# FiLM with tokens on partitions, h moved by DMA transposes, and queries and values taking turns

## The diff under test

FiLM's two rows of a unit (scale and shift, 512 numbers each, with the norm's own scale and bias folded in) are computed once with the batch on 16 partitions, stored to an internal DRAM tensor, and loaded for every unit to all 128 partitions by a broadcast load of 4 KB per partition (`gb`). VectorE applies norm and FiLM straight from PSUM with two passes; the norm on ScalarE, TensorE's transposes of y and the FiLM step on ScalarE are gone. The variance's epsilon is added by GpSimd instead of VectorE. h is split in halves and brought into the stationary layout by four DMA transposes per unit. The second bank of y no longer passes through a transpose bank, so y and the outputs use banks 6, 7, 5, 3. Queries and values take turns in TensorE's order, and the orders of ScalarE, VectorE, GpSimd and the SyncE queue are rearranged. The last unit's output is computed as the others' are. In the set-up the FiLM rows are made by passes over 512-wide rows on 16 partitions.

```diff
-LAST = (0, 1, 2, 7)
+PLAIN = ("k0", "k1", "k2", "k3", "q0", "q1", "q2", "q3", "v0", "v1", "v2", "v3")
+MIXED = ("k0", "k1", "k2", "k3", "q0", "v0", "q1", "v1", "q2", "v2", "q3", "v3")
+YBANK = (6, 7, 5, 3)
...
+        gb = sb("gb", [P, 2, D], F32)
+        hhl = sb("hhl", [P, 2, 2, D], F16)
+        film_d = nc.dram_tensor("film_rows", (2, B, 2 * D), F32, kind="Internal").ap()
+        def bank(order, kind, i):
+            return PROJ + order.index(f"{kind}{i}") % 3
...
         @block.sync
+            def h_move(v, t):
+                ...
+                sp.wait_ge(pool_hlo, n0)
+                if reused(v, 1):
+                    sp.wait_ge(pe_o, n1)
+                sp.dma_start_transpose(hT[:, :, :, P * t:P * t + P].rearrange("p a k n -> p (a k) n"),
+                                       hhl[:, t % 2].rearrange("p a n -> p (a n)")).then_inc(s_ht[t], 16)
+            def load_film_rows(v, L, b):
+                ...
+                    sp.wait_ge(dve_fb, n)
+                sp.dma_start(gb[:, :, :].rearrange("p a n -> p (a n)"), film_d[L][bass.ds(b, 1), :].to_broadcast((P, 2 * D))).then_inc(s_gb, 16)
...
+                query_move(u, 0)
                 key_move(u, 0)
-                query_move(u, 0)
-                key_move(u, 1)
+                h_move(v, 0)
+                load_film_rows(u, *rows)
                 query_move(u, 1)
+                h_move(v, 1)
                 if x:
                     load_x(*x)
+                h_move(v, 2)
+                key_move(u, 1)
+                h_move(v, 3)
+                query_move(u, 2)
                 key_move(u, 2)
-                query_move(u, 2)
+                query_move(u, 3)
                 key_move(u, 3)
-                query_move(u, 3)
...
+            sp.wait_ge(s_fst, 16)
+            film_vectors(1)
             load_weight(WK)
...
         @block.gpsimd
+                def h_lo(t):
+                    pool.wait_ge(act_hhi, 4 * v + t + 1)
+                    tt(hhl[:, t % 2, LO, :], yh[:, t, :], hhl[:, t % 2, HI, :], ALU.subtract).then_inc(pool_hlo, 1)
                 def y_std(t):
+                    tt(yvar[:, t:t + 1], ymv[:, t, 1:2], c1(Bu[0], EPSY), ALU.add).then_inc(pool_yvar, 1)
                     tt(yr_std[:, t:t + 1], yvar[:, t:t + 1], mhalf[:, 0:1], ALU.pow).then_inc(pool_ystd, 1)
-                    pool.tensor_scalar(ynb[:, t:t + 1], ymv[:, t, 0:1], yr_std[:, t:t + 1], -1.0, ALU.mult, ALU.mult).then_inc(pool_ynb, 1)
...
         @block.scalar
-                def y_norm(t):
-                    nc.scalar.activation(yh[:, t, :], ps[:, TAIL + (1 + t) % 3, :], ACT.Identity, bias=ynb[:, t:t + 1],
-                                         scale=yr_std[:, t:t + 1]).then_inc(act_yh, 1)
-                def film_in(c):
-                    nc.scalar.activation(zc(c), ps[:, TR + c % 2, :], ACT.Identity, bias=ghs[:, 4 + c:5 + c],
-                                         scale=ghs[:, c:c + 1]).then_inc(act_z, 1)
...
         @block.vector
-                    ts(yvar[:, t:t + 1], ymv[:, t, 1:2], c1(Bu[0], EPSY), None, ALU.add).then_inc(dve_yvar, 1)
+                def film_a(t):
+                    ...
+                    stt(yh[:, t, :], ps[:, YBANK[t], :], ymv[:, t, 0:1], gb[:, 0, :], ALU.subtract, ALU.mult).then_inc(dve_fa, 1)
+                def film_b(t):
+                    ...
+                    stt(yh[:, t, :], yh[:, t, :], yr_std[:, t:t + 1], gb[:, 1, :], ALU.mult, ALU.add).then_inc(dve_fb, 1)
...
         @block.tensor
-                def y_transpose(c):
-                    for t in range(NT):
-                        last = nc.tensor.transpose(ps[:, TR + c % 2, P * t:P * t + P], yh[:, t, P * c:P * c + P], ident[:, :])
+                def free(kind, i):
+                    p = order.index(f"{kind}{i}")
+                    if p >= 3:
+                        last, n = order[p - 3], 4 * u
+                    elif Bu:
+                        last, n = before[p + 9], 4 * v
+                    done = {"k": dve_kmax, "q": dve_q, "v": dve_vlo}[last[0]]
+                    pe.wait_ge(done, n + int(last[1]) + 1)
                 def output(t):
+                    pe.wait_ge(s_ht[t], 16 * (v + 1))
+                    pe.wait_ge(dve_fa, 4 * v + t + 1)
+                    product(YBANK[t], lambda a, k: hT[:, a, k, P * t:P * t + P], lambda b, k: W[:, b, k, :]).then_inc(pe_o, 1)
                 ...
+                    values(0)
                     queries(1)
+                    values(1)
                     queries(2)
-                if Bu:
-                    y_transpose(0)
-                    y_transpose(1)
+                    also("queries")
+                    values(2)
                     queries(3)
-                if Bu:
-                    y_transpose(2)
-                    y_transpose(3)
```

More of the change, by code:

```diff
@@ L505, in step @@
                     x_std(u + 1)
-                    x_lo(u + 1, 0)
                 if Bu:
                     y_std(0)
-                if N:
-                    x_lo(u + 1, 1)
-                if Bu:
[L512 to L515, removed]
-                if Bu:
-                    y_std(3)
-                if N:
-                    x_lo(u + 1, 3)
+                for t in range(NT):
+                    if N:
+                        x_lo(u + 1, t)
+                    if Bu and t < 3:
+                        y_std(t + 1)
                 if A:
@@ L645, in late_x, with step @@
                     late_hi(w, t)
-            def step(u, A, Bu, N, extra={}):
+            def step(u, A, Bu, N, extra={}, early=False):
                 v = u - 1
+                order = MIXED if Bu else PLAIN
                 def key_exp(c):
@@ L797, in step @@
                     q_hi(3)
+                    also("late")
+                    v_hi(3)
+                    return
+                if A:
+                    key_exp(0)
+                act.wait_ge(dve_af, v + 1)
+                if reused(u, 2):
+                    act.wait_ge(pe_y, 4 * v)
+                else:
+                    act.wait_ge(pe_bias, 4)
+                nc.scalar.activation(As[:, HI, :], af[:, :], ACT.Copy).then_inc(act_ahi, 1)
+                if A:
+                    key_exp(1)
+                also("key1")
+                if N:
+                    x_next(0)
+                if A:
+                    key_exp(2)
+                if N:
+                    x_next(1)
+                if A:
+                    key_exp(3)
+                if N:
+                    x_next(2)
+                tanh(0)
+                also("keys")
+                if A:
+                    k_hi(0)
+                    query_exp(0)
+                if N:
+                    x_next(3)
+                if A:
+                    k_hi(1)
+                    v_hi(0)
+                tanh(1)
+                also("query1")
+                if A:
+                    q_hi(0)
+                    query_exp(1)
+                h_hi(0)
+                if A:
+                    v_hi(1)
+                    q_hi(1)
+                tanh(2)
+                if A:
+                    query_exp(2)
+                h_hi(1)
+                tanh(3)
+                if A:
+                    v_hi(2)
+                h_hi(2)
+                also("queries")
+                if A:
+                    q_hi(2)
+                    query_exp(3)
+                h_hi(3)
+                if A:
+                    k_hi(2)
+                    if not early:
+                        v_hi(3)
+                    q_hi(3)
+                    k_hi(3)
                 also("late")
-                if A:
+                if early:
                     v_hi(3)
@@ L1098, in also @@
                         extra[name]()
+                if Bu is None:
+                    key_max(0)
+                    also("key0")
+                    key_max(1)
+                    also("key1")
+                    key_max(2)
+                    also("key2")
+                    key_max(3)
+                    also("keys")
+                    key_sum()
+                    query(0)
+                    also("query0")
+                    query_sum(0)
+                    query(1)
+                    also("query1")
+                    k_lo(0)
+                    query_sum(1)
+                    query(2)
+                    k_lo(1)
+                    query_sum(2)
+                    query(3)
+                    also("query3")
+                    query_sum(3)
+                    v_lo(0)
+                    k_lo(2)
+                    v_lo(1)
+                    k_lo(3)
+                    v_lo(2)
+                    v_lo(3)
+                    return
                 if N:
@@ L1347, in film, with product @@
                     last.then_inc(pe_film, 1)
-            def film_transpose(L):
-                pe.wait_ge(act_fcopy, 2 + 2 * L)
-                if L == 0:
-                    pe.wait_ge(dve_shift, 3)
-                else:
```

(59 more changed lines are left out.)

500 lines of the change are left out of this document (205 added, 295 removed).

## The computation

```python
def block(x, emb, mask, ...):                     # L0; L1 is alike
    xn = layernorm(x) * norm_scale + norm_bias
    q, k, v = xn @ Wq + bq, xn @ Wk + bk, xn @ Wv + bv      # k, v masked by token
    q = softmax(q, axis=-1)                       # within a head
    k = softmax(k, axis=tokens)
    attn = einsum('bhse,bhsd->bhed', k, v)
    y = einsum('bhtd,bhed->bhte', q, attn)
    scale, shift = split(silu(emb) @ film_emb_W + film_emb_b, 2)
    h = layernorm(y) * film_norm_scale + film_norm_bias      # scale and bias of the second norm
    h = h * (1.0 + scale[:, None, :]) + shift[:, None, :]
    return x + silu(h) @ film_out_W + film_out_b
```

## Baseline

| | |
|---|---|
| median of 3 runs | 1786.09 us (1785.26 to 1786.57) |
| profiled execution | 1781.79 us, span 1780.0 us |
| granted TensorE clock, mean | 0.977 |
| TensorE matmul busy | 1650.6 us, 93% of the span |
| VectorE busy | 1175.5 us, 66% |
| ScalarE busy | 970.9 us, 55% |
| GpSimd busy | 1019.5 us, 57% |
| DMA queue of SyncE | 38.3% of 16 engines |

### One profiled run, no edit

One profiled execution on the slowest core, in us unless ns is written; L12 is line 12 of the kernel. 1 busy time (PEld: TensorE's weight loads), 2 busy tenths in 40 slices (PEclk: granted clock), 3 DMA queues, 4 the chain that ended last, 5 costly groups with the idle time before them and its releaser, 6 DMA issues.

```text
span 1780.0 us, 30642 instructions
## 1 busy us (share of the span) xinstructions
PE 1650.6 (93%) x9969; PEld 862.5 (48%) x9969; DVE 1175.5 (66%) x2435; ACT 970.9 (55%) x1606; POOL 1019.5 (57%) x1144
## 2 busy tenths in 40 slices
PE   3878749999999999999999999999999999999896
PEld 1334325555555555555555555555455555555453
DVE  2745837667666767676676667676677666666663
ACT  1332525666555555566665555556666555555652
POOL 2050476666566666666666666666566666665633
PEclk9989879999999999999999999999999999999998
DMA  8270314533434343434344243435343343533422
GB/s 257 72 189 13 71 48 78 123 77 85 94 71 107 70 118 64 119 77 110 75 91 100 59 112 71 114 68 124 77 93 90 78 105 60 123 66 87 78 32 64
DMA packets 440860, 160.53 MB, mean 90 GB/s; under 512 B 407694, under 2 KB 415942, under 8 KB 440828
## 3 DMA queue, kind: packets, MB, share of 16 engines
q1 hardware_dynamic: 434556, 151.75, 38.3%
q10 hardware_dynamic: 6272, 8.39, 1.4%
HBM read 42.64 MB, written 16.78 MB: 33 GB/s over the span
## 4 chain that ended last, share of the span: by engine, by line
PE 46%; issue 19%; POOL 16%; ACT 9%; DVE 7%; ACTq 1%; POOLq 1%; DMA 0%; DVEq 0%; SPq 0%
PE ps L1369 36%; PE ps L1424 5%; POOL qf L378 4%; POOL xh L378 3%; POOL yr_std L378 2%; ACT th L684 2%; PE ps L1442 2%; DVE Vs L1076 1%; PE ps L1328 1%; POOL qhl L378 1%; PE ps L1345 1%; ACT z L677 1%; ACT qf L666 1%; POOL ynb L492 1%; ACT Vs L708 1%
## 5 line engine op out<-in xcount | busy, mean ns | idle before, releaser
L1369 PE MATMUL ps<-wsp,xT 128*128 128x512 f16 x3072 | 695.2, 381 | 19.9 <-DVE Vs L1076 19.9
L1369 PEld LDWEIGHTS ps<-wsp,xT 128*128 128x128 f16 x3072 | 297.1, 98 | 365.2 <-DVE Vs L1076 34.2
L1369 PE MATMUL ps<-xT,wsp 128*128 128x512 f16 x1536 | 360.0, 385 | 32.5 <-DMA xT<-yh 27.5
L1369 PE MATMUL ps<-wsp,hT 128*128 128x512 f16 x1488 | 328.3, 380 | 5.6 <-ACT hT L692 4.4
L652 ACT ACTIVATE kf<-kf,nkmax 128x512 f32<-128x512 f32 x128 | 91.6, 716 | 319.5 <-DVE nkmax L1028 319.5
L1369 PEld LDWEIGHTS ps<-xT,wsp 128*128 128x128 f16 x1536 | 148.0, 99 | 197.3 <-issue 43.1
L1369 PEld LDWEIGHTS ps<-wsp,hT 128*128 128x128 f16 x1488 | 145.6, 98 | 183.5 <-ACT hT L692 5.4
L378 POOL TENSOR_TENSOR xr<-xin,bo 128x512 f32<-128x512 f32 x128 | 158.9, 1275 | 108.5 <-DVE xr L1094 55.3
L378 POOL TENSOR_TENSOR qhl<-qf,qhl 128x512 f16<-128x512 f32 x128 | 163.0, 1273 | 93.6 <-ACT qhl L716 93.6
L378 POOL TENSOR_TENSOR xh<-xh 128x512 f16<-128x512 f32 x120 | 139.4, 1162 | 129.8 <-ACT xh L624 127.5
L1076 DVE SCALAR_TENSOR_TENSOR Vs<-ps,vms,Vs 128x512 f16<-128x512 f32 x128 | 95.7, 748 | 165.0 <-ACT Vs L708 165.0
(11 more groups left out here) (162 smaller groups left out, 2196.8 us busy)
## 6 DMA issues: line engine op xcount, KB each, us to landing
xin<-in_x SPq DMA_DIRECT2D x16, 1024.0 KB, 5.0
out<-xr SPq DMA_DIRECT2D x64, 256.0 KB, 2.1
madd<-in_mask_BxS_ik SPq DMA_DIRECT2D x16, 256.0 KB, 3.2
madd<-in_mask_BxSx_fk SPq DMA_DIRECT2D x16, 256.0 KB, 3.2
Ks<-khl SPq DMA_TRANSPOSE x128, 3.1
qT<-qhl SPq DMA_TRANSPOSE x128, 3.2
xT<-xh SPq DMA_TRANSPOSE x120, 3.1
wsp<-in_L_cond_Wk ACTq DMA_DIRECT2D x1, 1024.0 KB, 7.1
```

The source lines that it names most:

```text
L1369: last = mm(ps[:, bank, :], stationary(a, k), moving(b, k), start=(n == 0), stop=(n == 11))
```

## Expected

TensorE was taken to set the pace in the loops, with a floor near 47.0 us a step. 1786 - 46 (29 steps) + 4 (set-up) = 1744 us, range 1718 to 1778.

## Measured

The kernel now needs 1.5% more time.

The kernel after takes 1812.22 us (1811.25 to 1814.69, 4 runs), beside 1786.33 us for the kernel before on the same chip: a ratio of 1.0147, 95% interval 1.013 to 1.0165. It is 26 us slower; the prediction was 1744 us, with a range up to 1778 us. The profiled executions took 1812.86 us and, before, 1781.79 us (some 4 us under its median), with spans of 1810.4 and 1780.0 us.

What follows compares the result with a forecast made beforehand.

Steps and rivals of the forecast that it cites:

- transposes of y: TensorE's step in the loops: sixteen transposes go, two groups of eight at 0.87 us each, saving 1.74 us a step.
- the 0.48 us of bank wait: TensorE's one idle time in a step, a bank waiting for VectorE; alternating queries and values may remove it.
- the forecast floor of 47.0: TensorE's step in the loops: near 47.0 us without transposes and bank wait, from 49.20; 29 steps give back 64 us.
- a gain of 42: Whole kernel: 46 us gained over 29 loop steps, less 4 us for the set-up, from 1786 to 1744 us.
- Some 0.6 us of new waits a step: TensorE in the loops: expected new waits of 0.6 us a step, leaving 29 x (2.2 - 0.6) = 46 us gained.
- two tight places: Loops: h's fourth tile, after 3.1 us of DMA, arrives just when TensorE needs it; last keys equally tight for attention.
- Busy times leave room: Loops: VectorE rises from 34.2 to about 40.5 of 47.0 us; DMA engines, busy 0.41, have room for more.
- ScalarE loses eight passes: ScalarE in a loop step: eight passes fewer, counted among the moves off TensorE's path; no time given.
- The bytes of the row load fit in: DMA engines in the loops: busy 0.41, they have room for one more load beside four more transposes.
- The turns help: Loops: alternating queries and values spreads VectorE's reads, so TensorE's 0.48 us bank wait may go too.
- The set-up costs 4 us: Set-up: longer chains from 512-wide rows, a store and layer 1's weight loads queued behind it, estimated at +4 us.
- The other side: Loops: VectorE's order and in-order SyncE queue close a loop over late h and key moves, 50 us a step; slower: 0.11.

## Review

### Why the prediction was wrong

**The main cause.** The change did take the transposes of y (forecast at 1.74 us) and the 0.48 us of bank wait out of TensorE's step; its matmuls are busy for 47.3 us a step, near the forecast floor of 47.0. But the step went from 49.26 to 49.47 us, because TensorE now waits about 2.1 us a step in places where it had not waited before: in ten steps 13.7 us for h, 3.7 us for As and 3.5 us for the last keys, where there had been 4.8 us in all. The transposed h used to be a by-product of TensorE's own work; now it ends a relay over VectorE, ScalarE, GpSimd and one in-order DMA queue, which comes in late. By the spans of the profiled executions the kernel lost 30.4 us: 7.4 in the loops, 17.3 ahead of them (up to the end of the second step), 5.7 in the last two steps and the tail. The forecast had a gain of 42. Of the 72 us between the two, 53 lie in the loops, 13 ahead of them and 6 behind them.

**Two parts of it are shown by runs.** With one of VectorE's two new passes cut to 8 columns (FiLM's scale and the mean left out), all transposes kept, the step took 48.26 us and the kernel 1776.5 us, 0.5% under the kernel before instead of 1.5% over it; the waits for h and keys fell from 17.2 to 6.7 us in ten steps. That is 1.2 of the 2.5 us between 49.47 and 47.0. The cut lightens VectorE and shortens each tile's way at once; the run with the norm put back on ScalarE, below, speaks against the load by itself. With both passes cut the step was 48.46 us and the kernel 1777.5 us: no more to be had there. The chain of that run goes in every second step through the SyncE queue, from 938.5 us to the keys' landing at 955.6 us with hardly a gap. Plain copies of a quarter of h in place of its transposes, VectorE untouched, gave 0.7 us a step (48.80 us, 1790.5 us). The two were not cut together, so that their sum reaches 47.0 us is not shown. The floor itself is seen only in the last step of the loops, which took 46.97 to 47.01 us in the three runs with one or both passes cut.

**A third is read from the traces.** As is the float16 form of the attention product that y's products need. The wait for it comes in every second step and is the same, 3.5 to 3.8 us in ten steps, in the kernel after, with one pass cut, with both cut and with few bytes of h. In the kernel before GpSimd's sums of x and bias start 1.1 us after the step does (1044.32 for 1043.20) and are through when VectorE makes As; in the kernel after they wait for the output's stores, which stand last in the queue, start 3.4 us into the step (970.36 for 967.00), and VectorE's pass meets them. GpSimd and VectorE in the kernel after, then VectorE in the kernel before, from their timelines:

```profile
970.36 4.95 POOL L432 TENSOR_TENSOR xr<-xin,bo 128x512 f32<-128x512 f32 x4 [4.14 <-DMA out<-xr]
```

```profile
974.35 1.50 DVE L1193 TENSOR_TENSOR As<-af,As 128x512 f16<-128x512 f32 x1 [0.24 <-ACT As L787]
```

```profile
1050.25 0.69 DVE L1119 TENSOR_TENSOR As<-af,As 128x512 f16<-128x512 f32 x1 [0.29 <-ACT As L732]
```

The same instruction takes 1.50 instead of 0.69 us. The Trainium skill says on its page "SBUF — State Buffer", section "SBUF: two separate sides", that VectorE and GpSimd share a pair of ports as an exclusive lock: when an instruction of VectorE has two SBUF inputs and one of GpSimd reads SBUF, the one that starts first blocks the other until it is through. This trace agrees roughly: the pass has two SBUF inputs, starts while GpSimd's sums run, and ends about 0.5 us after the last of them, where it takes 0.69 us alone. No run took the collision away.

**Point by point.**

- *The transposes and the bank wait go, floor 47.0 us.* Right, with matmuls busy for 47.3 us a step. Queries and values run in one piece of 84 matmuls.
- *Some 0.6 us of new waits a step.* This is the step that failed: 2.1 us. The 1.5 us more make 44 us in 29 steps, the largest part of the miss of 72; the matmuls' 47.3 us instead of 47.0 make another 9. The forecast had named two tight places, the fourth tile of h and the last keys, and estimated that h arrives just when TensorE gets there; the 0.6 us had no sum behind it. It left out the third tile, which stands behind the 1 MB load of x in the queue (2.2 us in every second step), and the wait for As. The waits are also not separate prices: with that load moved one place up the kernel took 1804.8 us, only 7 us less, and TensorE still waited 19.9 us in ten steps instead of 20.9, now for the second tile and longer for the keys; with few bytes of h moved the wait for the keys doubled. This fits a ring, in which a late h makes a late output and this a late start of VectorE's next step; the ring as a whole was not isolated.
- *Busy times leave room: VectorE 40.5 of 47.0 us; DMA engines, at 0.41, can take more.* VectorE's figure was near (41.9 us; its two new passes take 0.75 and 0.99 us where up to 0.82 was assumed), the DMA engines rose to 0.55, and the conclusion did not follow. With the norm put back on ScalarE VectorE fell to 37.6 us a step and the kernel rose to 1819.1 us. So the sum of an engine's work did not set the step; how long a tile takes over four engines is what the waits point to.
- *ScalarE loses eight passes.* Right (285 to 235 us in 480) and no gain by itself: ScalarE was busy for 49% of the stretch.
- *The bytes of the row load fit in.* Right: with the rows brought to one partition the kernel took 1810.9 us, no difference.
- *The turns help.* Right, and by more than the 0.48 us: with them undone, in the one order tried, the kernel took 1854.7 us, TensorE waiting 92 us for banks in 29 steps.
- *The set-up costs 4 us.* It cost 17. The first attention product starts 8.1 us later; most of this is there at the first bias product of the second layer, which starts at 141.2 us instead of 133.9. The weights' place in the queue, behind the store of the FiLM rows, is not shown to be the cause: with the weights ahead of the store this product started at 140.0 us, within the 140.0 to 142.2 us of the runs that left the set-up as it was. The 9.1 us in the second step were not isolated. The traces show where they arise: the column maxima of the second layer's four weights, each of which needs a small product of TensorE among the others, come 10, 31, 53 and 70 us into this step instead of 10, 31, 47 and 55, the run of weight splits on GpSimd that comes last in the chain starts at 78 us instead of 70, and the granted clock of the step is 0.73 instead of 0.80.
- *The other side: a ring over VectorE and the SyncE queue, 50 us a step, 1810 us.* This is what happened in kind, with a chance of 0.11 for slower. That its 1810 us meet the measured 1812 is in part luck: the loops lost 7.4 us and not the 23 or so of a 50 us step, and what fills the difference lies ahead of the loops and behind them.

### What to carry to other kernels

Before a product's operand is moved from TensorE to a relay of VectorE, ScalarE, GpSimd and a DMA, add up the latency of the last tile through the whole relay, with each engine's fixed order and every transfer that stands ahead of it in the queue, and compare it with the moment when TensorE wants it; where several such places in one loop have next to no slack, expect waits that move from one to the other and not one small price. A mean busy share hides where an engine is full: VectorE, at 85% in the mean, was busy for 97% of the 20 us in the middle of a step (987 to 1007 us) and 73% of the ten at its start. Bulk loads and stores of an in-order queue are better placed in the stretch of the step where no transpose is due, or off that queue; here one place up gave 7 us, and other places were not tried. The Trainium skill's page "DMA: Bandwidth & Descriptors", section "Silent corruption: two transposing streams in flight at once", warns that transposes issued from two queues must not be in flight together, so that plain loads, not transposes, are what to move; no run here shows that.

### What was not expected of the hardware

- A transpose issued right behind a 1 MB load landed 6.2 us after its issue instead of about 3.2, and the next one in the queue held it for 3.49 instead of 1.24 us.
- A VectorE instruction over 8 or 16 columns (the scale of the query sums) took 0.87 us in the mean in the loops of the kernel after (0.63 to 1.09), and 0.44 us in the kernel before (0.17 to 1.03); FiLM's second pass, in SBUF alone, took 0.66 to 1.73 us.
- The loops, with the same instructions, settled to different periods: 49.47 us a step in the kernel after and 49.74 us in the run that differed in its set-up alone, whose single steps reach 53.8 us.
- The second step, in which the second layer's weights are made ready, took 102.7 us before and 108.8 to 111.9 us in the kernel after and all its variants, those without turns and without FiLM's passes too. Six of the nine variants have 108.8 to 109.1 us at a granted clock of 0.75 to 0.77 in this step, the kernel after and three variants 110.9 to 111.9 us at 0.73 or 0.74: the 3 us between them go with the clock, the rest does not.
